# A state-space scan and a mixture of experts over 2,048 tokens: five chunks of 256, 512, 512, 512, 256 tokens in place of four of 512

### What is the reference?

```python
def step(state, xs):
    dt_t, B_t, C_t, u_t = xs
    dA = jnp.exp(dt_t[:, :, None] * A[None])
    state = dA * state + (dt_t * u_t)[:, :, None] * B_t[:, None, :]
    y = jnp.einsum('bdn,bn->bd', state, C_t)
    return (state, y)
...
gu = jnp.einsum('nh,eih->nei', x, gu_w)
gate, up = (gu[..., :I], gu[..., I:])
inter = jax.nn.silu(gate) * up
inter_w = inter * W[:, :, None]
out = jnp.einsum('nei,ehi->nh', inter_w, dp_w)
```

### Which lines change?

The chunk size becomes a list. `SIZES` holds 256, 512, 512, 512, 256; buffers keep room for 512 tokens, and every operation on a chunk works on the first `SIZES[c]` columns (or `SIZES[c] // 128` tiles of tokens). There are five scan stages instead of four, and six with the experts of the last chunk. The number of quarters and of expert pairs in a stage does not depend on the chunk's size. Waits that counted halves of 512-token chunks count pieces of 256 tokens.

```diff
-    T = 512
-    CH = L // T
+    SIZES = [256, 512, 512, 512, 256]
+    T = max(SIZES)
+    CH = len(SIZES)
...
+        def start_of(c):
+
+            return sum(SIZES[:c])
+
+        def tiles_of(c):
+
+            return SIZES[c] // P
+
+        def halves_until(c):
+
+            return start_of(c) // (2 * P)
...
-                sp.dma_start(b_rep[:, hf, :], bc_dram[p % 2][bass.ds(i * HALVES + hf, 1), :].to_broadcast([P, T])) \
+                sp.dma_start(b_rep[:, hf, 0:SIZES[p]],
+                             bc_dram[p % 2][bass.ds(i * HALVES + hf, 1), 0:SIZES[p]].to_broadcast([P, SIZES[p]])) \
                     .then_inc(b_arrived[hf], 16)
...
-                    nc.gpsimd.tensor_tensor(prod[:, r, e, :], states[:, hf, d, :], c_repl[:, hf, :],
+                    nc.gpsimd.tensor_tensor(prod[:, r, e, 0:SIZES[p]], states[:, hf, d, 0:SIZES[p]],
+                                            c_repl[:, hf, 0:SIZES[p]],
                                             ALU.mult).then_inc(prod_done[hf], 1)
...
-                v.tensor_tensor_scan(states[:, hf, d, :], da_bank(p, i, e)[:], d_input[:, e, :],
+                v.tensor_tensor_scan(states[:, hf, d, 0:SIZES[p]], da_bank(p, i, e)[:, 0:SIZES[p]],
+                                     d_input[:, e, 0:SIZES[p]],
                                      carry[:, d, bass.ds(i * HALVES + hf, 1)], ALU.mult, ALU.add) \
                     .then_inc(scan_done, 1)
...
-                        last = mm(ps[:], w_gu[:, s, k * 2 * P + o:k * 2 * P + o + P], h_moe[:, k, :],
+                        last = mm(ps[:, 0:SIZES[m]], w_gu[:, s, k * 2 * P + o:k * 2 * P + o + P], h_moe[:, k, 0:SIZES[m]],
                                   start=(k == 0), stop=(k == KH - 1))
...
-                    last = mm(out_ps[k][:], w_down[rows, s, k * P:(k + 1) * P], inter[rows, s % 2, :],
+                    last = mm(out_ps[k][:, 0:SIZES[m]], w_down[rows, s, k * P:(k + 1) * P], inter[rows, s % 2, 0:SIZES[m]],
                               start=False, stop=stop, skip_group_check=True)
```

More of the change, by code:

```diff
@@ L62, in adaln_mamba_moe @@
     GU = KH * 2 * P
+    assert sum(SIZES) == L and all(size % (2 * P) == 0 for size in SIZES)
     assert N == HALVES * BODIES and PAIRS == QUARTERS + 1 and DB == 4 and KH == 2 and R == P \
@@ L575, in pair_tanh @@
                 rows = rows_of(j)
-                nc.scalar.activation(act[rows, q, :], gate_ps[q][rows, :], ACT.Tanh, scale=0.5).then_inc(th_ready, 1)
+                nc.scalar.activation(act[rows, q, 0:SIZES[m]], gate_ps[q][rows, 0:SIZES[m]], ACT.Tanh, scale=0.5).then_inc(th_ready, 1)
             def outputs(m):
@@ L587, in router @@
                     sca.wait_ge(negmax_ready, p + 1)
-                    for t in range(TT):
+                    for t in range(tiles_of(p)):
                         nc.scalar.activation(e_val[:, t, :], logits[:, t, 0:E], ACT.Exp,
                                              bias=neg_max[:, t:t + 1])
-                    nc.scalar.activation(sh_th[:], logits[:, :, E:E + 1], ACT.Tanh, scale=0.5) \
+                    nc.scalar.activation(sh_th[:, 0:tiles_of(p), :], logits[:, 0:tiles_of(p), E:E + 1], ACT.Tanh, scale=0.5) \
                         .then_inc(e_val_ready, 1)
@@ L623, in piece @@
                         for b in range(DB):
-                            last = nc.scalar.activation(y[:, b, :], u[:, b, :], ACT.Copy,
+                            last = nc.scalar.activation(y[:, b, 0:SIZES[p]], u[:, b, 0:SIZES[p]], ACT.Copy,
                                                         scale=d_sk[:, b:b + 1])
@@ L672, in _, with norm_stats, norm_root @@
             post_step, post_sync = steps(dve_post, 0)
-            def norm_stats(step, sync, src):
-                for t in range(TT):
+            def norm_stats(step, sync, src, tt):
+                for t in range(tt):
                     step(v.bn_stats(stats[:, t, :], src[:, t, :]))
                 sync()
-                for t in range(TT):
+                for t in range(tt):
                     step(v.bn_aggr(mean_var[:, t, :], stats[:, t, :]))
                 sync()
-            def norm_root(step, sync):
-                step(v.tensor_scalar(var_eps[:], mean_var[:, :, 1], EPS, None, ALU.add))
+            def norm_root(step, sync, tt):
+                step(v.tensor_scalar(var_eps[:, 0:tt], mean_var[:, 0:tt, 1], EPS, None, ALU.add))
                 sync()
-                step(v.tensor_scalar(newton[:].bitcast(i32), var_eps[:].bitcast(i32), 1, None,
+                step(v.tensor_scalar(newton[:, 0:tt].bitcast(i32), var_eps[:, 0:tt].bitcast(i32), 1, None,
                                      ALU.arith_shift_right))
                 sync()
-                step(v.tensor_scalar(rstd[:].bitcast(i32), newton[:].bitcast(i32), -1.0, float(0x5F3759DF),
+                step(v.tensor_scalar(rstd[:, 0:tt].bitcast(i32), newton[:, 0:tt].bitcast(i32), -1.0, float(0x5F3759DF),
                                      ALU.mult, ALU.add))
@@ L692, in norm_root, with norm_apply @@
                 for _ in range(3):
-                    step(v.tensor_tensor(newton[:], rstd[:], rstd[:], ALU.mult))
+                    step(v.tensor_tensor(newton[:, 0:tt], rstd[:, 0:tt], rstd[:, 0:tt], ALU.mult))
                     sync()
-                    step(v.scalar_tensor_tensor(newton[:], newton[:], -0.5, var_eps[:], ALU.mult, ALU.mult))
+                    step(v.scalar_tensor_tensor(newton[:, 0:tt], newton[:, 0:tt], -0.5, var_eps[:, 0:tt], ALU.mult, ALU.mult))
                     sync()
-                    step(v.scalar_tensor_tensor(rstd[:], newton[:], 1.5, rstd[:], ALU.add, ALU.mult))
+                    step(v.scalar_tensor_tensor(rstd[:, 0:tt], newton[:, 0:tt], 1.5, rstd[:, 0:tt], ALU.add, ALU.mult))
                     sync()
-            def norm_apply(src, ready):
-                for t in range(TT):
+            def norm_apply(src, ready, tt):
+                for t in range(tt):
                     last = v.tensor_scalar(x_norm[:, t, :], src[:, t, :], mean_var[:, t, 0:1], rstd[:, t:t + 1],
@@ L780, in pre_piece @@
                 if k == 1:
-                    v.tensor_copy(u_raw[:, :, 0:TAPS - 1], u_raw[:, :, T:T + TAPS - 1]).then_inc(hist_saved, 1)
+                    end = SIZES[max(c - 1, 0)]
+                    v.tensor_copy(u_raw[:, :, 0:TAPS - 1], u_raw[:, :, end:end + TAPS - 1]).then_inc(hist_saved, 1)
                 elif k == 2:
                     dve.wait_ge(x_arrived, (c + 1) * 16)
-                    norm_stats(pre_step, pre_sync, x)
+                    norm_stats(pre_step, pre_sync, x, tiles_of(c))
                 elif k == 3:
-                    norm_root(pre_step, pre_sync)
+                    norm_root(pre_step, pre_sync, tiles_of(c))
                 elif k == 4:
-                    norm_apply(x, xn_ready)
+                    norm_apply(x, xn_ready, tiles_of(c))
                 if 10 <= k < 10 + DB:
@@ L869, in pair_gate @@
                 rows = rows_of(j)
-                v.scalar_tensor_tensor(act[rows, q, :], act[rows, q, :], 1.0, gate_ps[q][rows, :], ALU.add, ALU.mult) \
+                v.scalar_tensor_tensor(act[rows, q, 0:SIZES[m]], act[rows, q, 0:SIZES[m]], 1.0,
+                                       gate_ps[q][rows, 0:SIZES[m]], ALU.add, ALU.mult) \
                     .then_inc(act_ready, 1)
@@ L877, in pair_up @@
                 rows = rows_of(j)
-                up = gate_ps[q][SH:2 * SH, :] if is_shared(j) else up_ps[q][:]
-                v.tensor_tensor(up_ps[q][rows, :], act[rows, q, :], up, ALU.mult).then_inc(product_ready, 1)
+                up = gate_ps[q][SH:2 * SH, 0:SIZES[m]] if is_shared(j) else up_ps[q][:, 0:SIZES[m]]
+                v.tensor_tensor(up_ps[q][rows, 0:SIZES[m]], act[rows, q, 0:SIZES[m]], up, ALU.mult).then_inc(product_ready, 1)
             def pair_weigh(m, j, s, arrivals):
@@ L888, in pair_weigh @@
                 rows = rows_of(j)
-                v.tensor_tensor(inter[rows, q, :], up_ps[q][rows, :], w_rep[rows, s, :], ALU.mult).then_inc(inter_ready, 1)
+                v.tensor_tensor(inter[rows, q, 0:SIZES[m]], up_ps[q][rows, 0:SIZES[m]], w_rep[rows, s, 0:SIZES[m]],
+                                ALU.mult).then_inc(inter_ready, 1)
             def finish(m):
                 x = x_mid[m % 2]
-                for k in range(TT // 2):
-                    dve.wait_ge(oT_ready, m * (TT // 2) + k + 1)
+                for k in range(tiles_of(m) // 2):
+                    dve.wait_ge(oT_ready, halves_until(m) + k + 1)
                     v.tensor_tensor(x[:, 2 * k:2 * k + 2, :], x[:, 2 * k:2 * k + 2, :],
@@ L907, in gating @@
                 for b in range(DB):
-                    last = v.scalar_tensor_tensor(tmp_c[:, b, :], bank[b][:] if p == 0 else y[:, b, :], 0.5,
-                                                  z_gate[:, b, :], ALU.mult, ALU.mult)
+                    last = v.scalar_tensor_tensor(tmp_c[:, b, 0:SIZES[p]],
```

(39 more changed lines are left out.)

127 lines of the change are left out of this document (67 added, 60 removed).

### What does the profiler show before the change?

How to read it: one execution, slowest core, us unless ns; L and a number is a source line. 1 busy time by engine, 2 the same in 40 slices (tenths; PEclk the granted TensorE clock), 3 DMA queues, 4 the chain that set the end, 5 groups by cost and what they waited for, 6 DMA issues and landing times.

```text
span 1224.1 us, 10719 instructions
## 1 busy us (share of the span) xinstructions
PE 1000.2 (82%) x2394; PEld 440.0 (36%) x2400; DVE 1020.3 (83%) x1247; ACT 384.2 (31%) x619; POOL 705.6 (58%) x530
## 2 busy tenths in 40 slices
PE   7657476867969987967977996967888889999997
PEld 4213122523323332623323432623333336444443
DVE  5699999799999999699999999789999996443443
ACT  3534364232322641142333542152222221111111
POOL 0287689276758977076858977269999990000000
PEclk8878798888989997988988998999999999999999
DMA  4212121334433542343433552334455442444441
GB/s 143 54 43 61 34 61 45 103 90 111 129 86 111 162 125 65 108 118 100 121 96 115 144 139 86 91 112 138 121 140 147 133 124 73 129 129 124 127 128 64
DMA packets 84497, 129.46 MB, mean 106 GB/s; under 512 B 11740, under 2 KB 32860, under 8 KB 84324
## 3 DMA queue, kind: packets, MB, share of 16 engines
q1 hardware_dynamic: 84144, 128.41, 35.7%
q10 hardware_dynamic: 308, 0.54, 0.2%
HBM read 126.01 MB, written 2.90 MB: 105 GB/s over the span
## 4 chain that ended last, share of the span: by engine, by line
DVE 44%; PE 22%; issue 11%; ACT 2%; DVEq 1%; DMA 0%; ACTq 0%; SPq 0%
DVE d_bu L847 13%; PE bank L1141 12%; DVE states L862 11%; PE bank L1152 7%; DVE inter L889 4%; DVE bank L879 4%; DVE act L870 3%; DVE tmp_a L796 2%; PE bank L1188 2%; ACT bank L569 1%; DVE z_gate L774 1%; PE bank L1135 1%; DVE u L807 0%; DVE x_norm L818 0%; PE bank L1206 0%
## 5 line engine op out<-in xcount | busy, mean ns | idle before, releaser
L1141 PE MATMUL bank<-h_moe,w_gu 128*128 128x512 f32 x1024 | 501.1, 635 | 112.0 <-DVE inter L889 103.1
L451 POOL TENSOR_TENSOR prod<-states,c_repl 128x512 f32<-128x512 f32 x256 | 354.5, 1390 | 226.6 <-DVE states L862 226.5
L1141 PEld LDWEIGHTS bank<-h_moe,w_gu 128*128 128x128 f32 x1024 | 201.2, 202 | 397.6 <-issue 352.7
L862 DVE TENSOR_TENSOR_SCAN states<-bank,carry,d_bu 128x512 f32<-128x512 f32 x248 | 313.3, 1277 | 28.6 <-DVE d_bu L847 14.0
L569 ACT ACTIVATE bank<-dt,a_neg 128x512 f32<-128x512 f32 x256 | 176.1, 690 | 495.6 <-DVE states L862 495.3
L460 POOL TENSOR_TENSOR y<-y,prod 128x512 f32<-128x512 f32 x192 | 280.7, 1462 | 17.3 <-ACT y L624 1.5
L1152 PE MATMUL bank<-inter,w_down 128*128 128x512 f32 (+1 forms) x528 | 248.3, 593 | 1.4 <-DVE inter L889 1.4
L847 DVE TENSOR_TENSOR d_bu<-dtu,b_rep 128x1024 f32<-128x1024 f32 x124 | 207.7, 1675 | 0.7 <-issue 0.5
L576 ACT ACTIVATE act<-bank 128x512 f32<-128x512 f32 x132 | 77.1, 584 | 228.0 <-PE bank L1141 198.3
L1152 PEld LDWEIGHTS bank<-inter,w_down 128*128 128x128 f32 (+1 forms) x528 | 99.8, 190 | 124.6 <-issue 124.2
L870 DVE SCALAR_TENSOR_TENSOR act<-act,bank 128x512 f32<-128x512 f32 x132 | 88.5, 670 | 60.7 <-ACT act L576 60.7
(11 more groups left out here) (126 smaller groups left out, 557.4 us busy)
## 6 DMA issues: line engine op xcount, KB each, us to landing
w_gu<-pair_w SPq DMA_DIRECT2D x132, 256.0 KB, 2.7
w_rep<-w_scratch SPq DMA_DIRECT2D x264, 128.0 KB, 2.9
w_down<-pair_w SPq DMA_DIRECT2D x132, 128.0 KB, 2.0
b_rep<-bc_scratch SPq DMA_DIRECT2D x64, 256.0 KB, 3.7
c_repl<-bc_scratch SPq DMA_DIRECT2D x64, 256.0 KB, 4.2
x_tok<-x_in SPq DMA_DIRECT2D x4, 512.0 KB, 3.7
out_dram<-x_mid SPq DMA_DIRECT2D x4, 512.0 KB, 3.1
w_in<-in_proj SPq DMA_DIRECT2D x1, 1024.0 KB, 6.8
```

Of the source, the lines that this page charges most:

```text
L451: nc.gpsimd.tensor_tensor(prod[:, r, e, :], states[:, hf, d, :], c_repl[:, hf, :], ALU.mult).then_inc(prod_done[hf], 1)
L862: v.tensor_tensor_scan(states[:, hf, d, :], da_bank(p, i, e)[:], d_input[:, e, :], carry[:, d, bass.ds(i * HALVES + hf, 1)], ALU.mult, ALU ...
L1141: last = mm(ps[:], w_gu[:, s, k * 2 * P + o:k * 2 * P + o + P], h_moe[:, k, :], start=(k == 0), stop=(k == KH - 1))
```

### How fast was the old version?

| what | value |
|---|---|
| time, median of 3 runs | 1224.12 us (1223.44 to 1228.05) |
| the profiled execution's own time | 1225.92 us |
| its span in the trace | 1224.1 us |
| TensorE busy | 1000.2 us (82%) |
| VectorE busy | 1020.3 us (83%) |
| GpSimd busy | 705.6 us (58%) |
| ScalarE busy | 384.2 us (31%) |
| mean granted clock of TensorE | 0.934 of full |

### Faster or slower?

Change in run time: +2.4%.

The kernel after takes 1254.59 us (median of 4 runs, 1252.88 to 1256.02) beside 1224.66 us before (4 runs): a ratio of 1.0239, 95% interval 1.0215 to 1.0264. It is 30 us slower.

What follows compares the result with a forecast made beforehand. The prediction took GpSimd to limit one half-filled stage and TensorE the other; pricing the prologue and six stages, it summed 45 + 126 + 253 + 279 + 262 + 190 + 113 = 1268 us and forecast 1266, range 1236 to 1292.

Steps and rivals of the forecast that it cites:

- prologue: Work before stage 0: its chain of small steps halves only in part, from 57 to 45 us.
- last experts: Final stage, experts of 256 tokens: 33 pairs are 86 us, with routing and transposes 113.
- stage 1: Second scan stage, half the experts: GpSimd's time a quarter stays, so 253 us (-26).
- stage 2: Full stage with scan, experts and preparation: stays at 279 us.
- Stage 4: New stage, scan of 256 tokens beside experts of 512: TensorE holds it, 190 us.
- stage 0: First scan stage: scans half as much but still prepares a 512-token chunk, about 126 us (-57).
- stage 3: The old stage without preparation now prepares a short chunk: 262 us, +19 over 243.
- GpSimd's 6.0 us a quarter: Loop of stage 1: GpSimd's work stays whole, so the 6.6 us a quarter can't fall far.
- TensorE's 5.1 us a pair: New stage 4: all expert pairs of a 512-token chunk hold it at this pace, 190 us.
- The way to a faster kernel that the prediction named: Short stages halve fully (prologue 35, stage 0 105, last 95), stage 1 240, stage 3 255: 1199 us; faster 0.1.
- half-filled stages that overlap badly: Middle stages: GpSimd limits one, TensorE the other; 165 us given back against 19 and a further stage of 190.

### Why was the prediction right?

The forecast was slower, 1266 us (1236 to 1292), and the kernel took 1254.59.

**The main cause.** The change shortens the start and the end, where the scan and the experts do not run beside each other, and that is worth 164.3 us as measured (prologue 57.4 to 39.2, first scan 182.6 to 122.0, last experts 183.0 to 97.5). It pays with one further stage of overlapped work: four middle stages take 993.9 us where three took 801.0, 192.9 more. By tokens alone the middle should have grown by a sixth (3.5 chunks of scan and of experts instead of 3), 133.5 us, and the kernel would be 31 us faster. The other 59 us make it 28.5 us slower. Of these 59, 29 lie in one uneven stage, and 14 to 25 are the fixed price of a stage; both are worked out below. The rest, 5 to 16 us, no run assigns; the preparation lies in it, of which the middle stages now hold 2.5 chunks instead of 2.

**The fixed price of a stage.** A stage has nearly the same number of instructions whatever its chunk (VectorE 282 with 256 tokens and 305 with 512). With eight chunks of 256 tokens, where no stage is uneven, an overlapped stage takes 164.7 us against 280 for 512 tokens, so the second of two half stages adds 50 us, and that kernel took 1384 us. Without the preparation of a next chunk the price was 27 to 47 us. A good part of it stands in VectorE's busy time, which for two half stages is 292.9 us (two times 146.44) against 258.8 for a whole one, 34 of the 50 (its waits for GpSimd included): its scan takes 741 ns for 256 columns and 1279 for 512. A rough split for the half stage of 135.1 us, which lies 14 us above half of 243: its 32 quarters at 3.5 us are 112 us, where half of the 6.6 of before would be 105, so about half of the price is in the quarters and half at the start and the end of the stage. This is an estimate; how the rest divides between the boundary of a stage, the routing and the first body without pairs, no run took apart. In the kernel after, the sum by tokens already holds the price three and a half times, and four stages pay it: half of 27 to 50, so 14 to 25 of the 59 us, by estimate.

**The stage that is uneven.** In stage 1 the scan and the preparation are whole and the experts half, and it takes 257.9 us. The two even stages with the same preparation, 177.7 us (256 tokens, measured with only the start cut short) and 279.9 (512), have their middle at 229: stage 1 lies 29 us above it. (The same kind of even stage differed by 10 us between two kernels, so the 29 is good to some 5 us.) GpSimd holds the loop of stage 1: it makes up three quarters of the chain of waits there, and with its additions cut to 32 of 512 columns in that stage alone the stage took 240.8 us. So 17 us are shown to be GpSimd's; the other 12 are not assigned to an engine, though VectorE, busy for 94% of the loop after that cut, is next. Two of the 12 stand at the end of the stage: the output projection took 9.15 us at a granted clock of 0.78, and 6.91 at 1.00 in stage 2. Stage 4, the reverse case, is no loss: its 187.0 us lie at or a little under the middle of the even stages without preparation, 189 to 194. TensorE sets it, at 5.12 us a pair; with half of the pair matmuls it took 161.7.

**Point by point.** Forecast and measured: prologue 45 and 39.2, stage 0 126 and 122.0, stage 1 253 and 257.9, stage 2 279 and 279.9, stage 3 262 and 269.1, stage 4 190 and 187.0, last experts 113 and 97.5; sum 1268 and 1252.6. The mechanism was right where the prediction staked its direction. It said that GpSimd's 6.0 us a quarter (a 32nd of a stage) would keep stage 1 long, and GpSimd was busy for 93.41 of 96 us of that loop; it said that TensorE's 5.1 us a pair would make the new stage cost 190, and TensorE took 5.12 us a pair and the stage 187.0.

**The term that was mis-sized.** It is the last stage, the experts of 256 tokens alone, forecast at 113 us with routing at the start and transposes at the end. The pairs were right (33 at 2.59 us are 85.5), but 27 us were put around them, and 12 were measured. The rows of before had said so: 183 us less 33 pairs at 5.14 leaves 13, and that part runs once, whatever the chunk. This term is 15.5 us too long and the whole sum 15.4: the misses of the other stages, up to 7 us each way, cancel by luck. The way to a faster kernel that the prediction named had this term nearly right (95).

**What the prediction's explanation left out.** The prediction laid the loss on half-filled stages that overlap badly, one held by GpSimd and one by TensorE. That was about half of the cause: the one held by TensorE lost nothing against even stages, and the fixed price was not named. With half-filled stages as the only cause, eight chunks of 256 tokens would have taken about 1220 us by the estimate made before that run, and they took 1384. Cutting only the end (512, 512, 512, 256, 256) would have gained 15 us, and it measured the same as before (ratio 1.0028, 1.0000 to 1.0056). Cutting only the start (256, 256, 512, 512, 512) lost 5.4%: it puts an even stage of 178 us and an uneven one of 259 in the place of one full stage of 279, to save 91 us in the prologue and stage 0.

### What carries over to other kernels?

Shorter first and last chunks cut the fill and the drain of a pipeline, but each further stage has a fixed price: run an even stage at half size, and multiply what it costs over half by the number of stages added, before trusting a gain counted in tokens. Where a stage overlaps two works, halving one of them saves only down to the next full engine: look up in the stage's own loop which engine that is, and prefer the cut that thins its work. Take the fixed rest of a stage from the rows as the stage less its loop, not as a share of it.

### What did the runs show of the hardware?

**GpSimd and VectorE stop each other for a whole instruction.** The loop of stage 1 after, GpSimd and then VectorE in order of time (start, us, instruction):

```profile
326.70 1.28 POOL L469 TENSOR_TENSOR prod<-states,c_repl 128x512 f32<-128x512 f32 x1
328.12 2.06 POOL L479 TENSOR_TENSOR y<-y,prod 128x512 f32<-128x512 f32 x1
330.14 1.26 POOL L469 TENSOR_TENSOR prod<-states,c_repl 128x512 f32<-128x512 f32 x1
331.36 0.18 POOL L474 COPY carry<-states 128x4 f32 x1
331.55 1.27 POOL L479 TENSOR_TENSOR y<-y,prod 128x512 f32<-128x512 f32 x1
332.78 2.26 POOL L469 TENSOR_TENSOR prod<-states,c_repl 128x512 f32<-128x512 f32 x1
```

```profile
326.94 2.12 DVE L870 TENSOR_TENSOR d_bu<-dtu,b_rep 128x1024 f32<-128x1024 f32 x1
...
331.14 1.28 DVE L885 TENSOR_TENSOR_SCAN states<-bank,carry,d_bu 128x512 f32<-128x512 f32 x1
332.34 0.40 DVE L914 TENSOR_TENSOR inter<-bank,w_rep 128x256 f32<-128x256 f32 x1
332.65 1.25 DVE L870 TENSOR_TENSOR d_bu<-dtu,b_rep 128x1024 f32<-128x1024 f32 x1
```

`d_bu`, 1.25 us when it starts first (332.65), takes 2.12 when GpSimd's 1.28 us product is under way (326.94); GpSimd's next addition then takes 2.06 instead of 1.27, and its product beside the early `d_bu` 2.26 instead of 1.26. The scans, with one input in PSUM, run beside GpSimd at 1.28. So GpSimd's 93.41 busy us of 96 contain waits for VectorE, and VectorE's busy time contains waits for GpSimd. Less work on GpSimd does not end them. `d_bu` in this loop, in the kernel after and then with GpSimd's additions cut to 32 columns:

```profile
L870 DVE TENSOR_TENSOR d_bu<-dtu,b_rep 128x1024 f32<-128x1024 f32 x15 | 23.6, 1576 | 0.0
L871 DVE TENSOR_TENSOR d_bu<-dtu,b_rep 128x1024 f32<-128x1024 f32 x13 | 24.7, 1898 | 0.0
```

Its mean rose from 1.58 to 1.90 us, since GpSimd's product now starts just before it in most quarters. The Trainium skill ("SBUF — State Buffer", section "Who interferes with whom") says that a VectorE instruction with two SBUF inputs and a GpSimd one that reads SBUF exclude each other for a whole instruction, by the order of issue; these rows agree.

**The same stage can fall into a better or a worse rhythm.** The 256-beside-256 stage without preparation took 135.1 us in one kernel and 145.0 in another with the same work. VectorE's `d_bu` in its loop and GpSimd's product beside it, first with only the end cut short, then with all chunks short:

```profile
1096.75 0.78 DVE L870 TENSOR_TENSOR d_bu<-dtu,b_rep 128x512 f32<-128x512 f32 x1
1096.94 1.18 POOL L469 TENSOR_TENSOR prod<-states,c_repl 128x256 f32<-128x256 f32 x1
1100.31 0.68 DVE L870 TENSOR_TENSOR d_bu<-dtu,b_rep 128x512 f32<-128x512 f32 x1
1100.36 1.22 POOL L469 TENSOR_TENSOR prod<-states,c_repl 128x256 f32<-128x256 f32 x1
```

```profile
1202.71 0.72 POOL L469 TENSOR_TENSOR prod<-states,c_repl 128x256 f32<-128x256 f32 x1
1202.87 1.12 DVE L870 TENSOR_TENSOR d_bu<-dtu,b_rep 128x512 f32<-128x512 f32 x1
1206.70 0.73 POOL L469 TENSOR_TENSOR prod<-states,c_repl 128x256 f32<-128x256 f32 x1
1206.80 1.17 DVE L870 TENSOR_TENSOR d_bu<-dtu,b_rep 128x512 f32<-128x512 f32 x1
```

In the first loop `d_bu` starts just before GpSimd's product, which waits (1.17 to 1.23 us instead of 0.73); in the second it starts just after it and waits itself. Once each loop runs evenly, `d_bu` lasts 0.68 to 0.78 us in the first and 1.12 to 1.18 in the second, and a quarter takes 3.5 us in the first and 3.9 in the second.
